# Tail of a fused two-layer block: transposing DMAs for the turns from the ninth tile on, weights requested during attention, first tiles closer together

### What is the reference?

```python
x = x + LN(scan_block(LN(x)))      # layer 0
x = x + LN(conv_ffn(LN(x)))
x = x + LN(attention(LN(x)))       # layer 1: ctx, then y = bitlinear(ctx, wo)
x = x + LN(ffn(LN(x)))

def bitlinear(x, w):               # ternary weights, activations rounded to 8 bits
    xq = act_quant(rmsnorm(x)); wq = weight_quant(w)
    return einsum('bsd,ed->bse', xq, wq)
def ffn(x):                        # low rank: 1024 -> 256 -> 4096 -> 256 -> 1024
    P = einsum('bsd,dr->bsr', x, U1)
    H = gelu(einsum('bsr,rf->bsf', P, V1) + b1)
    Q = einsum('bsf,fr->bsr', H, U2)
    return einsum('bsr,rd->bsd', Q, V2) + b2
```

### What does the change do?

From tile 8 on (`TX = 8`), `flip` and `turn` leave TensorE. After rounding, VectorE subtracts the constant in place as bf16 (`whole`), and a transposing DMA on SyncE's queue writes the turned tile where `take` wrote it; a second one does the same for the normalised tile. `take` and `accept` fall away for these tiles. The first four tiles are set four slots apart in place of eight, from slot -39 on, with the fourth where it was. The weights' requests, on GpSimd's queue, move ahead to attention's slot 128 of its 151; there SyncE also requests `b1`, `b2` and the first four x tiles. VectorE's wait for the biases moves from the tail's start to the first use.

```diff
...
@@ -1817,6 +1818,13 @@
             E.dma_start(out=m.vg[t % 6][:, :, 0:64],
                         in_=rows.rearrange("(a g) (t d) -> t a g d", g=16, d=64)).then_inc(
                 s.v_in[t % 6], 16)
+        if u == NQ:
+            E.wait_ge(s.b_S, 16 * (NW - 1))
+            E.dma_start(out=m.b1[:], in_=d.b1[:]).then_inc(s.ld_const, 16)
+            E.dma_start(out=m.b2rep[:], in_=d.b2[:].broadcast_to([128, 1024])).then_inc(s.ld_const, 16)
+        if u == NQ + 1:
+            for n in range(4):
+                E.dma_start(out=m.fxs[n][:], in_=tiles(d.x2)[n]).then_inc(s.xio[n], 16)
         if u == 16 * (NW - 1):
             E.wait_ge(s.q_z, 2 * NT)
             for b in range(2):
@@ -2010,9 +2018,25 @@
                 attn_turn(E, m, s, 4 * (k + 1) + i - 11)
-def attn_gpsimd(E, m, s, own):
+def tail_weights(E, m, s, d):
+    v1_r = d.v1.rearrange("(c p) f -> p c f", p=128)
+    u2_r = d.u2.rearrange("(c p) n -> p c n", p=128)
+    E.wait_ge(s.b_S, 16 * (NW - 1))
+    E.wait_ge(s.b_pp, 24 * NW)
+    E.dma_start(out=m.u1[:], in_=d.u1.rearrange("(c p) n -> p c n", p=128)).then_inc(s.ld_low, 16)
+    for j in range(2):
+        E.dma_start(out=m.v1[:, :, 2048 * j:2048 * (j + 1)],
+                    in_=v1_r[:, :, 2048 * j:2048 * (j + 1)]).then_inc(s.ld_up, 16)
+        E.dma_start(out=m.u2[:, 16 * j:16 * (j + 1), :],
+                    in_=u2_r[:, 16 * j:16 * (j + 1), :]).then_inc(s.ld_rank, 16)
+    E.dma_start(out=m.v2[:], in_=d.v2.rearrange("(c p) f -> p c f", p=128)).then_inc(s.ld_rank, 16)
+def attn_gpsimd(E, m, s, d, own):
     for u in USLOTS:
         k, i = u // 16, u % 16
+        if u == NQ:
+            tail_weights(E, m, s, d)
         if k + 1 < NW:
             if i < 9:
                 quant_gpsimd(E, m, s, own, k + 1, i)
@@ -2069,10 +2093,50 @@
     return n if rest == 0 and 0 <= n < NT else None
+TX = 8
+def crossed_tail(n):
+    return 16 * ((n - TX) // 2 + 1)
+def step(g, d):
+    for n in range(4):
+        if g == d + 12 + 4 * n:
+            return n
+    n = due(g, d)
+    return n if n is not None and n >= 4 else None
+def turned_uses():
+    uses = []
+    for g in TSLOTS:
+        for kind, d in (("turn", FIRST + 16), ("flip", FIRST + 3)):
+            n = step(g, d)
+            if n is not None and n < TX:
+                uses.append((kind, n))
+    return uses
+TURNED = turned_uses()
+def wait_turned(E, s, kind, n):
+    at = TURNED.index((kind, n)) - 1
+    if at >= 0:
+        kind, n = TURNED[at]
+        if kind == "flip":
+            E.wait_ge(s.o_take, n + 1)
+        else:
+            E.wait_ge(s.x_take, NT + n + 1)
 def measured(g):
     for n in range(4, NT):
-        if 32 * (n // 4 - 1) - 43 + 5 * (n % 4) == g:
+        if 32 * (n // 4 - 1) - 43 + 5 * (n % 4) + (6 if n < 8 else 0) == g:
             return n
     return None
@@ -2130,16 +2194,25 @@
     attention_over(E, s)
     E.wait_ge(s.o_max, 4)
-    for n in range(4):
-        fetch_x(n)
-    E.dma_start(out=m.b1[:], in_=d.b1[:]).then_inc(s.ld_const, 16)
-    E.dma_start(out=m.b2rep[:], in_=d.b2[:].broadcast_to([128, 1024])).then_inc(s.ld_const, 16)
     for g in TSLOTS:
+        n = step(g, FIRST + 2)
+        if n is not None and n >= TX:
+            E.wait_ge(s.o_mm, 2 * n - 2)
+            E.wait_ge(s.o_int, n - TX + 1)
+            E.dma_start_transpose(out=m.cqT[n % 2], in_=m.ozt[n % 2][:].bitcast(BF16)).then_inc(
+                s.o_xb[n % 2], 16)
+        n = step(g, FIRST + 16)
+        if n is not None and n >= TX:
+            k, t = n // 4, n % 4
+            E.wait_ge(s.f_p, 2 * k - 2)
+            E.wait_ge(s.x_norm, NT + n + 1)
+            E.dma_start_transpose(out=m.fxnT[k % 2][:, :, 128 * t:128 * (t + 1)],
+                                  in_=m.fxn[n % 2][:]).then_inc(s.f_xb[n % 2], 16)
         n = due(g, OUT + 5)
         if n is not None:
             E.wait_ge(s.y_done, NT + n + 1)
             E.dma_start(out=y_t[n], in_=m.fxs[n % XT][:]).then_inc(s.xio[n % XT], 16)
-        n = due(g, FIRST + 20)
+        n = step(g, FIRST + 20)
         if n is not None and n + 4 < NT:
             fetch_x(n + 4)
         for n in range(4, NT - 4):
@@ -2153,7 +2226,9 @@
 def tail_scalar(E, m, s):
     def quantise(n):
         k, t = n // 4, n % 4
-        if n >= 2:
+        if n >= TX + 2:
+            E.wait_ge(s.o_xb[n % 2], crossed_tail(n - 2))
+        elif n >= 2:
             E.wait_ge(s.o_turn, n - 1)
         E.activation(m.ozt[n % 2][:], m.ocs[n % 8], AF.Identity, bias=m.cmagic[:],
                      scale=m.osm[k % 3][:, 6, t:t + 1])._wait_ge(s.o_small, k + 1).then_inc(s.o_z, 1)
...
@@ -2225,6 +2302,10 @@
             E.wait_ge(s.o_mm, 2 * n - 2)
         E.tensor_scalar(m.cqT[n % 2], m.opsT, -MAGIC, None, ALU.add)._wait_ge(
             s.o_turn, n + 1).then_inc(s.o_take, 1)
+    def whole(n):
+        E.tensor_scalar(m.ozt[n % 2][:].bitcast(BF16), m.ozt[n % 2][:], -MAGIC, None, ALU.add)._wait_ge(
+            s.o_z, n + 1).then_inc(s.o_int, 1)
     def close(n, half):
         v, bs = m.opm[n % 2], m.fbst[4 + n % 2]
@@ -2265,6 +2346,8 @@
     def add_bias(n):
         y, o, bs = m.ob[n % 2], m.fpo[n % 2], m.fbst[2 + n % 2]
+        if n == 0:
+            E.wait_ge(s.ld_const, 112)
         if n >= 2:
             E.wait_ge(s.y_done, NT + n - 1)
         E.wait_ge(s.y_mm, NT + n + 1)
@@ -2277,7 +2360,6 @@
     attention_over(E, s)
     E.wait_ge(s.o_ss, 4)
-    E.wait_ge(s.ld_const, 112)
     for g in TSLOTS:
         for c in ranked(g):
             if c % 32 == 31:
@@ -2285,19 +2367,22 @@
         n = due(g, OUT + 1)
         if n is not None:
             add_bias(n)
-        n = due(g, FIRST + 17)
-        if n is not None:
+        n = step(g, FIRST + 17)
+        if n is not None and n < TX:
             accept(n)
-        n = due(g, FIRST + 13)
+        n = step(g, FIRST + 13)
         if n is not None:
             stats(n)
         for half in (1, 0):
-            n = due(g, FIRST + 7 + half)
+            n = step(g, FIRST + 7 + half)
             if n is not None:
                 close(n, half)
-        n = due(g, FIRST + 4)
-        if n is not None:
+        n = step(g, FIRST + 4)
+        if n is not None and n < TX:
             take(n)
+        n = step(g, FIRST + 1)
+        if n is not None and n >= TX:
+            whole(n)
         n = measured(g)
         if n is not None:
             ctx_maxima(E, m, s, n)
@@ -2307,20 +2392,14 @@
 def tail_tensor(E, m, s):
     def flip(n):
-        if n >= 2:
-            E.wait_ge(s.x_take, NT + n - 1)
-        elif n:
-            E.wait_ge(s.o_take, n)
+        wait_turned(E, s, "flip", n)
         E.wait_ge(s.o_z, n + 1)
         for c in range(8):
             ins = E.transpose(m.opsT[:, c, :], m.ozt[n % 2][:, 128 * c:128 * (c + 1)], m.idh[:])
         ins.then_inc(s.o_turn, 1)
     def turn(n):
-        if n + 1 < NT:
-            E.wait_ge(s.o_take, n + 2)
-        else:
-            E.wait_ge(s.x_take, NT + n)
+        wait_turned(E, s, "turn", n)
         E.wait_ge(s.x_norm, NT + n + 1)
         for c in range(8):
             ins = E.transpose(m.fpsT[:, c, :], m.fxn[n % 2][:, 128 * c:128 * (c + 1)], m.ident[:])
@@ -2329,7 +2408,10 @@
     def multiply(n, half):
         o = target(m, n)
         if half == 0:
-            E.wait_ge(s.o_take, n + 1)
+            if n < TX:
+                E.wait_ge(s.o_take, n + 1)
+            else:
+                E.wait_ge(s.o_xb[n % 2], crossed_tail(n))
         if n == 3:
             E.wait_ge(s.o_tl if half else s.o_half, 2)
         elif n >= 11 and half:
@@ -2345,7 +2427,11 @@
     def low(k, i):
         if i == 0:
-            E.wait_ge(s.x_take, NT + 4 * k + 4)
+            if 4 * k < TX:
+                E.wait_ge(s.x_take, NT + 4 * k + 4)
+            else:
+                for b in range(2):
+                    E.wait_ge(s.f_xb[b], crossed_tail(4 * k + 2))
         wait_tail_bank(E, s, ("low", 2 * k + i))
         for c in range(8):
             ins = E.matmul(m.fpsH[TBANK["low", 2 * k + i] % 3][:], m.u1[:, c, 128 * i:128 * (i + 1)],
...
@@ -2422,9 +2508,6 @@
 def tail_gpsimd(E, m, s, d, own):
-    v1_r = d.v1.rearrange("(c p) f -> p c f", p=128)
-    u2_r = d.u2.rearrange("(c p) n -> p c n", p=128)
-
     def close(n):
         v, sm, t = m.opm[n % 2], m.osm[n // 4 % 3], n % 4
         E.tensor_scalar(v[:, 2:3], v[:, 1:2], sm[:, 8, t:t + 1], 1e-5, ALU.mult, ALU.add)._wait_ge(
...
```

More of the change, by code:

```diff
@@ L101, in __init__ @@
         self.o_max, self.o_ss, self.o_small = sem("o_max"), sem("o_ss"), sem("o_small")
-        self.o_z, self.o_turn = sem("o_z"), sem("o_turn")
+        self.o_z, self.o_turn, self.o_int = sem("o_z"), sem("o_turn"), sem("o_int")
+        self.o_xb, self.f_xb = sems("o_xb", 2), sems("f_xb", 2)
         self.o_take, self.o_mm, self.o_cl = sem("o_take"), sem("o_mm"), sem("o_cl")
@@ L2171, in norm @@
         v = m.fpv[n % 2]
-        if n >= 2:
+        if n >= TX + 2:
+            E.wait_ge(s.f_xb[n % 2], crossed_tail(n - 2))
+        elif n >= 2:
```

(24 more changed lines are left out.)

### What does the profiler show before the change?

The page is one execution under the profiler, slowest core; times in us unless marked ns, Lnnn a source line. Parts: engine busy times, 40 slices in busy tenths (PEclk is TensorE's granted clock), DMA queues, the critical chain, the costliest instruction groups (busy, mean ns, idle before and its releaser), DMA issues.

```text
span 2399.8 us, 36113 instructions; the slowest of 8 cores (2372.7 to 2399.8 us)
## 1 busy us (share of the span) xinstructions
PE 2033.9 (85%) x10718; PEld 944.8 (39%) x10718; DVE 1796.5 (75%) x3086; ACT 1587.4 (66%) x2462; POOL 1100.3 (46%) x1437
## 2 busy tenths in 40 slices
PE   3898666699999999999998699999982689998995
PEld 1344223244444444444443244444442244444442
DVE  5779858999999999999886668888864445555543
ACT  3777477765656565656895547777774377777664
POOL 4678710355656555555547511211101435555544
PEclk8999878899999999999999899999995899999997
DMA  9798796320303030302457468989798721222111
GB/s 278 238 308 284 238 297 187 103 72 34 106 27 97 34 90 33 91 36 88 158 183 246 165 132 138 159 147 155 116 183 180 158 81 69 99 104 97 71 45 79
DMA packets 254919, 324.55 MB, mean 135 GB/s; under 512 B 176734, under 2 KB 182878, under 8 KB 254732
## 3 DMA queue, kind: packets, MB, share of 16 engines
q1 hardware_dynamic: 244136, 301.78, 46.3%
q10 hardware_dynamic: 4612, 15.22, 1.6%
q0 software_dynamic: 5984, 5.24, 1.5%
HBM read 227.29 MB, written 75.50 MB: 126 GB/s over the span
## 4 chain that ended last, share of the span: by engine, by line
PE 41%; DVE 26%; issue 9%; ACT 7%; POOL 7%; DMA 7%; SPq 2%; ACTq 0%; POOLq 0%; DVEq 0%
PE c_psH L1399 10%; PE c_psO L1434 9%; PE b_psP L1952 5%; PE f_psO L2342 3%; DVE c_cv L1274 2%; PE f_psH L2361 2%; PE f_psQ L2374 2%; DVE c_mnb L1288 2%; DVE c_w L497 2%; PE b_psP L1960 2%; DVE c_mxb L1287 2%; PE f_psO L2391 1%; DVE c_cv L1276 1%; PE a_psY L851 1%; PE f_psH L2351 1%
## 5 line engine op out<-in xcount | busy, mean ns | idle before, releaser
L1399 PE MATMUL c_psH<-c_xqT,c_w 128*128 128x512 bf16 x2048 | 505.0, 392 | 75.0 <-DVE c_cv L1276 74.1
L1399 PEld LDWEIGHTS c_psH<-c_xqT,c_w 128*128 128x128 fp8e4 x2048 | 199.9, 100 | 336.9 <-issue 125.4
L1181 ACT ACTIVATE c_cv<-c_psH,c_cw 128x512 f32<-128x512 f32 x256 | 175.0, 684 | 199.1 <-PE c_psH L1399 198.6
L1434 PE MATMUL c_psO<-c_w,c_h2b 128*128 128x512 fp8e4 x1024 | 243.7, 384 | 11.5 <-DVE c_h2b L1310 9.6
L1858 ACT ACTIVATE b_pr<-b_psS,b_nb,b_scl 128x128 bf16<-128x128 f32 x512 | 192.4, 463 | 85.3 <-DVE b_nb L1899 74.7
L1434 PE MATMUL c_psO<-c_w,c_h2a 128*128 128x512 fp8e4 x1024 | 243.7, 382 | 1.9 <-DVE c_h2a L1310 1.9
L1274 DVE SCALAR_TENSOR_TENSOR c_cv<-c_psH,c_cw,c_cv 128x510 f32<-128x510 f32 x256 | 189.3, 739 | 70.4 <-ACT c_cv L1181 69.3
L1952 PE MATMUL b_psP<-b_xqT,c_w 128*128 128x512 bf16 x1024 | 233.2, 381 | 3.9 <-ACT b_vtok L1847 2.6
L2180 ACT ACTIVATE f_hs<-f_psH,f_b 128x512 bf16<-128x512 f32 x256 | 167.1, 688 | 90.4 <-PE f_psH L2361 89.6
L1276 DVE SCALAR_TENSOR_TENSOR c_cv<-c_psH,c_cw,c_cv 128x510 f32<-128x510 f32 x256 | 191.6, 748 | 9.1
L1200 ACT ACTIVATE c_ur<-c_uf,cmagic 128x512 f16<-128x512 f32 x256 | 179.3, 711 | 22.8 <-DVE c_h2b L1310 9.1
(11 more groups left out here) (311 smaller groups left out, 4247.2 us busy)
## 6 DMA issues: line engine op xcount, KB each, us to landing
c_h2b<-c_w2t SPq DMA_DIRECT2D x58, 512.0 KB, 5.8
c_xs<-x SPq DMA_DIRECT2D x52, 512.0 KB, 4.7
c_xr<-x SPq DMA_DIRECT2D x32, 512.0 KB, 3.4
x<-c_xr SPq DMA_DIRECT2D x32, 512.0 KB, 2.6
c_h2a<-x SPq DMA_DIRECT2D x8, 2048.0 KB, 10.0
b_ctx<-b_cx SPq DMA_DIRECT2D x32, 512.0 KB, 4.2
c_h2a<-b_ctx SPq DMA_DIRECT2D x32, 512.0 KB, 5.6
a_xs<-x SPq DMA_DIRECT2D x24, 512.0 KB, 8.2
```

Of the source, the lines that this page charges most:

```text
L1181: E.activation(m.cv[i % 4][:], m.psH[i % 2][:], AF.Identity, scale=m.cw[:, 1, i:i + 1])._wait_ge(s.c_up, g + 1).then_inc(s.c_mid, 1)
L1399: ins = E.matmul(h[:], m.w1[:, c, 128 * i:128 * (i + 1)], m.cxqT[k % 2][:, c, :], start=(c == 0), stop=(c == 7))
L1434: ins = E.matmul(o[:, 512 * half:512 * (half + 1)], m.h2[k % 2][:, c, 128 * t:128 * (t + 1)], m.w2[:, c, 512 * half:512 * (half + 1)], sta ...
```

### How long did it take before?

| | |
|---|---|
| median of 3 runs | 2410.22 us (2407.43 to 2492.13) |
| profiled execution | 2401.43 us, span of its slowest core 2399.8 us |
| busy shares of the span: TensorE, VectorE, ScalarE, GpSimd | 85%, 75%, 66%, 46% |
| GpSimd's DMA queue (q0, the tail's weights) | 5984 packets, 5.24 MB |
| transposing DMA of attention, 128x512, issue to landing, median | 3.3 us |
| tail, ScalarE's GELU of one hidden chunk, 128x512 | 688 ns |
| VectorE's copies out of the shared PSUM bank, `take` and `accept` | 692 and 678 ns |

### What happened to the run time?

The edit cost 1.3% of the run time.

The changed kernel took 2437.76 us (median of 5 runs) against 2407.55 us for the kernel before in the same series: 1.0133 times as long, 95% interval 1.0113 to 1.0153, some 32 us slower (30 by the two medians). In some executions the cores of one die hold a lower clock and take longer; the ratios and intervals here leave these out, the medians do not. The profiled execution took 2435.76 us.

A forecast was written before the change was run, and what follows sets the result against it. The prediction took TensorE to bound the steady loop; from 2410 us it subtracted 20 us for the passage from attention to the loop and 23 us for the loop, giving 2367 us, range 2340 to 2402.

The forecast's parts named there:

- a passage from attention to the loop 20 us shorter: From attention's last slots to the tail's steady loop: net gain of about 20 us from earlier requests and denser first tiles.
- a loop 23 us shorter: Tail's steady loop: 23 us gained, mainly by leaving out TensorE's flip and turn for 24 tiles.
- 10 us more on attention's end: Attention's last slots: about 8 MB of early requests compete with its transposes, costing 10 us.
- The forecast's reason: Attention's end: early loads share the DMA engines with awaited transposes, and their issues stand in the same in-order queue.
- 30 us off the opening: Between attention and the loop: 30 us saved, 14 for the bias wait, the rest for denser first tiles.
- TensorE bounds the loop: Steady loop: TensorE is busy for 389.0 of 426.6 us and so sets the loop's time.
- turns taken off it come back as 22 us: Steady loop: leaving out a flip and a turn for 24 tiles, 0.9 us per tile, takes off 22 us.
- four or five slots (7 to 9 us): Steady loop: time the order leaves for the transposing DMAs to land, with little spare.
- the 6.6 allowed: Steady loop: each transposing DMA was allowed twice the 3.3 us of attention's and still expected to land in time.
- The waits around the shared PSUM bank that were to vanish: Steady loop: a few us of waits around the shared bank go together with the flips and turns.
- The forecast's own slow case: Late transposing DMAs cost TensorE some 2 us per tile (50 us), attention's end loses 25 us: about 2430 us.

### Why was the prediction wrong?

The forecast was 2367 us, 43 us faster, from a passage from attention to the loop 20 us shorter and a loop 23 us shorter. The kernel came out some 32 us slower. Two causes carry it: the requests moved into attention stretched attention by 35.9 us and returned 7.3, and the transposing DMAs made the loop 19.0 us longer than TensorE's turns had. The stretches are means of eight cores: attention from its first to its last weighing (the product of probabilities and values), the opening from there to the first hidden chunk, the loop from the first to the last hidden chunk.

**"10 us more on attention's end" was the term that failed most; it measured 35.9 us.** Attention took 396.0 us before and 431.9 after. With all early requests put back to the tail's start it took 396.0 again; with bias and x put back and the weights left early, 421.9. So the weights on GpSimd's queue cost 25.9 us and SyncE's own requests on top of them 10.0. The forecast's reason, an in-order queue that the requests share with attention's transposes, holds for SyncE's requests alone, the smaller part. The DMA engines were already 81% busy there, and about 7.8 MB came on top (5.24 MB of weights, 0.5 MB of bias, 2 MB of x, as written). The damage shows at the issuing side: a transposing DMA of attention's end had taken 1.17 us to issue (median) and took 2.09, the longest 6.5. They come about every 1.7 us there and TensorE's weighings wait for them, so that each delay goes onto the path; six buffers of probabilities did not cover them. Whether it is the bytes of the weights or their number of packets that holds the issues was not told apart. The Trainium skill, in "DMA: Bandwidth & Descriptors", section "Issuing engines are not separate DMA queues", says that DMAs of all issuing engines run on the same 16 DMA engines and interleave. By that rule it protects nothing that the weights stand in another engine's queue, and the trace agrees: 25.9 us lost with SyncE's queue left as it was.

**"30 us off the opening" was the right mechanism and too large; it measured 21.9 us.** The opening went from 81.2 to 59.3 us. Denser first tiles and the bias wait moved away gave 14.6 of it, the early weights 7.3, the early bias and x tiles nothing (59.0 with them late).

**"TensorE bounds the loop", so that turns taken off it come back as 22 us, failed.** The loop went from 443.9 to 463.5 us, and with the turns back on TensorE to 444.5. The forecast took 389.0 busy us of 426.6 for a bound, and the 37.6 us between them were mostly waits for others. Two limits lay above TensorE, and either alone holds the loop up. The mean loops, in us:

| | rounding where it was | rounding three slots earlier |
|---|---|---|
| DMA turn late, as changed | 463.5 | 463.6 |
| DMA turn in time | 452.7 (store behind it) | 425.4 (VectorE's pass `whole` and DMA earlier too) |
| turns on TensorE | 444.5 | 429.9 |

The first limit is the late turn. The forecast's allowance of "four or five slots (7 to 9 us)" for the DMA took a slot for 1.7 us, its average. But a slot without one of a tile's own products is 0.86 us of TensorE's work (the two products of a hidden chunk, in and out, 0.43 us each), and such slots stand between the rounding and the product with `wo`; one of them also has the four matmuls of a finished tile's output (1.26 us). So TensorE reaches the product early. From the start of a rounding at 2149.80 to the product at 2156.95 it took 7.15 us. The landing, 3.6 us median, was better than the 6.6 allowed; the issue came late, because SyncE works in order and a store of the tile finished before, which waits for GpSimd's add of 2.35 us, stood ahead of it. Moving that store one slot back took 10.8 us off the loop: the DMA was issued 0.08 us after VectorE's pass in place of 1.11, and landed in 2.8 us.

The second limit is ScalarE. In slots 5 to 7 of each tile it does the rescaling of a finished tile, the rounding and the eviction (the two copies of the product with `wo` out of PSUM) beside its GELUs, and TensorE waits for the banks that they free: 24.8 us for GELUs alone from 2030 to 2330 with the store behind the DMA, 10.7 us with rounding, pass and DMA three slots earlier. The limit was there before the change, though the waits for GELUs hardly showed (2.9 us from 2050 to 2330): with all turns on TensorE the rounding three slots earlier took the loop from 444.5 to 429.9 us. Only 4.6 of these 14.6 us are less idle time. The other 9.9 are TensorE's busy time for the same work, 401.5 to 391.6 us, and its clock stood at 1.2 GHz instead of 2.4 for 10.2 us of the loop in place of 19.6. In the kernel before (core 1) it fell to that level five times in the loop, three of them (2054.2, 2115.6 and 2238.5 us) at the end of 2.0 us in which TensorE waited for ScalarE's eviction. ScalarE's low busy share (302 us of 427) hid all this. With both limits eased, turning by DMA (425.4 us) beats turning on TensorE (429.9) by 4.5 us in the loop, not by the 22 forecast, and in the whole time not at all (0.9993 and 0.9988 of the kernel before, intervals that overlap).

The waits around the shared PSUM bank that were to vanish did, but others took their place: from 2050 to 2360 us the products waited 18.7 us for the DMA directly. The forecast's own slow case, late turns and 25 us lost at attention's end for about 2430 us, is in kind what happened, but the range ended at 2402.

VectorE's pass over the rounded tile (`whole`), 0.42 us alone, stretched to 1.75 and up to 2.37 us beside GpSimd's add, and looked like a cause. It was none: with the pass at 0.43 us in every tile and the store behind the DMA the loop stayed at 452.6 us.

With the DMA in time and the rounding where it was, the loop is still 452.7 us, 8.2 above that with turns on TensorE, and the two traces say where that goes. TensorE's busy time falls from 401.5 to 388.6 us, 12.9 and not the 22 of the turns, while its clock stands at the lower level for 38.8 us in place of 19.6; its idle time grows from 42.9 to 64.1, with the waits for GELUs up from 13.1 to 39.1 over the whole loop. So most of the work taken off TensorE came back as waits for ScalarE and as a lower clock. No experiment changed these two by themselves.

Open: the 425.4 us run also moved pass and DMA, so that the 27 us between it and 452.7 belong to the rounding only as far as the waits for the DMA were gone already (2.7 us left).

### What carries over to other kernels?

A load moved to an earlier, "idle" time is free only if nothing there waits for DMA: look at the DMA share and at the issue times of the transfers on the path in the new place, not at the engine that asks for the load. Before work is taken off the engine that seems to bound a loop, find the burst of every other engine within one period; average shares hide it, and a latency given in slots must be counted in the time of those very slots. Work taken off an engine can come back as its waits for the next one. In an in-order queue, put the transfer that somebody waits for ahead of the store that waits for somebody.

### What did the runs show of the hardware?

- While 5.24 MB of converting loads ran on GpSimd's queue (fp32 weights written as bf16), SyncE's instructions that issue DMAs were held: a 16 KB request took 11.34 us to issue against 1.62 us before, and one transposing DMA of 128x512 up to 12.1 us against a median of 1.17. Such loads are not the only occasion: in the kernel before a transposing DMA of attention took up to 7.5 us to issue with nothing on GpSimd's queue.
- A transposing DMA of 128x1024 two-byte elements took 1.35 us to issue and landed 3.6 us after its issue (medians) in the changed kernel, where DMA engines were 37% busy; with no store ahead of it, 1.22 and 2.8 us. One of 128x512 had a median of 3.3 us from issue to landing in attention.
- VectorE's pass over 128x1024 fp16 in SBUF took 0.42 us alone; begun during GpSimd's add it ended 0.3 us after the add (2185.84 and 2185.54). The Trainium skill, "SBUF — State Buffer", section "SBUF: two separate sides", calls the port pair that the two engines share an exclusive lock, which a GpSimd instruction or a VectorE instruction in a 2-port perf mode holds for its whole length. If the pass runs in such a mode, it waits the add out by that rule, and the trace agrees.
- In the loop TensorE's granted clock fell to the lower of its two levels at the end of waits of 1.7 to 4.0 us (core 1 before, core 7 after), in all for 17.1 us per core in the kernel before and 38.0 in the changed one. A matmul of 128x512 took 379 ns in the median and up to 634 in the same loop.
